# The first tiles of a mixture-of-experts layer: tile 0's rows and the late slots in other PSUM banks, and another order of VectorE's steps

### What is the reference?

```python
x = x + xattn(layernorm(x), ctx_1024, Wq, bq, Wk, bk, Wv, bv)
# ffn of layernorm(x), added to x:
topk_s, topk_i = jax.lax.top_k(softmax(xn @ gate_w + gate_b), 2)
wf = ...                                  # (1024, 8): the scores at the chosen places, 0 elsewhere
for i in range(8):
    wi = wf[:, i:i + 1]
    h = relu(xf * wi @ w1[i] + b1[i])     # 128 -> 512
    y = h @ w2[i] + b2[i]                 # 512 -> 128
    out = where(wi > 0, y, out)
```

### Which lines change?

Tile 0's rows are summed in bank 1 instead of bank 7, and the late slots in bank 3 instead of bank 1. With that, `layer2(0)` no longer waits for `add_b2(0)`; `layer2(1)` waits for it instead, and the second half of `layer1(1)`, which writes bank 3, waits for `late_rows`. On VectorE, `home_rows` moves behind two small steps (`f3`, `ftok`), `add_b2(0)` moves from ahead of `scale_rows(1)` to behind `relu_half(1)`, and `scale_rows(3)` from behind `relu_half(1)` to ahead of it. On TensorE, `turn_x(2)` moves one matmul forward within `layer1(1)`.

```diff
-        home_bank = bank[7][:, 0:D + 1]
+        home_bank = bank[1][:, 0:D + 1]
-        late_slot = bank[1][:, 0:5 * T].rearrange("p (k j) -> p k j", k=5)
+        late_slot = bank[3][:, P:P + 5 * T].rearrange("p (k j) -> p k j", k=5)
...
                 if j == 0:
-                    dve.wait_ge(b2_loaded, 16)
-                    add_b2(0)
                     scale_rows(1)
                     relu_half(0)
                 elif j == 1:
...
                     scale_rows(2)
                     late_table()
                     dve.wait_ge(xsT_ps, 2)
+                    scale_rows(3)
                     relu_half(1)
-                    scale_rows(3)
+                    dve.wait_ge(b2_loaded, 16)
+                    add_b2(0)
                     late_goals()
...
-            home_rows()
             settled(first_at)
             f3_at = step(dve.tensor_tensor(f3[:, :, :], chosen[:, 0:T, :], over_t(first[:, 0:E]), ALU.mult))
             settled(f3_at)
             ftok_at = step(dve.tensor_reduce(ftok[:, :], f3[:, :, :], AX_X, ALU.add))
+            home_rows()
             settled(ftok_at)
...
                 for c in part:
+                    if j == 1 and c == HALF:
+
+                        pe.wait_ge(late_src_ready, 1)
...
-                    if j == 1 and c == HALF - 1:
+                    if j == 1 and c == 0:
                         turn_x(2)
...
-                if j == 0:
+                if j == 1:
 
                     pe.wait_ge(xb2_ready, 1)
-                elif j == 1:
-
-                    pe.wait_ge(late_src_ready, 1)
-                else:
+                elif j >= 2:
                     pe.wait_ge(y_ready, j - 1)
```

### What did one profiled run look like?

How to read it: one execution, slowest core, us unless ns; L and a number is a source line. 1 busy time by engine, 2 the same in 40 slices (tenths; PEclk the granted TensorE clock), 3 DMA queues, 4 the chain that set the end, 5 groups by cost and what they waited for, 6 DMA issues and landing times.

```text
span 52.2 us, 1451 instructions
## 1 busy us (share of the span) xinstructions
PE 45.0 (86%) x457; PEld 42.1 (81%) x457; DVE 33.6 (64%) x176; ACT 22.4 (43%) x81; POOL 31.3 (60%) x71
## 2 busy tenths in 40 slices
PE   0999979999999999888988999999999999995000
PEld 0999757979999999677957998999999999984000
DVE  0008699618658969979899949985784885653000
ACT  4702147797957669900024252462363264510000
POOL 4730648972000797283877777777777777677520
PEclk9999999999999999999999999999999999999955
DMA  0399449999999999710962122657876561111110
GB/s 0 90 259 248 52 60 379 317 323 307 394 378 311 291 337 337 277 36 5 274 184 54 54 54 54 219 139 227 263 234 244 162 257 50 50 47 46 39 48 13
DMA packets 10616, 9.29 MB, mean 178 GB/s; under 512 B 1972, under 2 KB 8127, under 8 KB 10605
## 3 DMA queue, kind: packets, MB, share of 16 engines
q1 hardware_dynamic: 9080, 7.09, 44.9%
q0 software_dynamic: 640, 1.23, 8.5%
q10 hardware_dynamic: 885, 0.84, 4.7%
HBM read 6.29 MB, written 1.22 MB: 144 GB/s over the span
## 4 chain that ended last, share of the span: by engine, by line
PE 37%; DVE 17%; POOL 14%; issue 13%; DMA 7%; SPq 4%; POOLq 2%; ACT 1%; DVEq 0%; ACTq 0%
POOL out L400 12%; PE bank L1067 8%; DMA bq_sb<-in_L_xattn_bq 7%; PE bank L1096 5%; PE bank L939 4%; PE bank L980 4%; PE bank L1041 3%; DVE top_at L688 2%; PE bank L933 2%; POOL rstd L331 2%; POOLq L62 2%; PE bank L986 2%; PE bank L972 2%; DVE own_hot L728 1%; SPq L247 1%
## 5 line engine op out<-in xcount | busy, mean ns | idle before, releaser
L903 PE MATMUL bank<-ones_bf 128*128 128x128 bf16 x136 | 11.6, 245 | 1.2 <-POOL ones_bf L307 1.2
L400 POOL DMA_INDIRECT out<-y_sb,dst_row x10 | 9.9, 986 | 3.9 <-issue 2.9
L903 PEld LDWEIGHTS bank<-ones_bf 128*128 128x128 bf16 x136 | 10.5, 112 | 1.3 <-POOL ones_bf L307 1.2
L395 POOL DMA_INDIRECT gat<-token_rows,src_row x9 | 8.8, 980 | 3.3 <-issue 2.4
L331 POOL TENSOR_TENSOR rstd<-varp,half 128x4 f32<-128x4 f32 x4 | 4.1, 1032 | 8.5 <-DVE varp L653 5.2
L523 ACT COPY xsT<-bank 128x128 f32<-128x128 f32 x10 | 2.7, 265 | 14.1 <-PE bank L1058 14.1
L1067 PE MATMUL bank<-xsT,w_sb 128*128 128x128 f32 x56 | 7.7, 281 | 0.1
L1096 PE MATMUL bank<-w_sb,hT 128*128 128x128 f32 x56 | 7.6, 277 | 0.0
L1067 PEld LDWEIGHTS bank<-xsT,w_sb 128*128 128x128 f32 x56 | 6.9, 192 | 0.4 <-ACT xsT L523 0.2
L1096 PEld LDWEIGHTS bank<-w_sb,hT 128*128 128x128 f32 x56 | 6.9, 192 | 0.0
L817 DVE TENSOR_SCALAR hT<-bank,b1T 128x128 f32<-128x128 f32 x14 | 4.3, 346 | 2.8 <-PE bank L1067 2.8
(11 more groups left out here) (168 smaller groups left out, 86.9 us busy)
## 6 DMA issues: line engine op xcount, KB each, us to landing
w_sb<-in_L_ffn_w SPq DMA_DIRECT2D x9, 256.0 KB, 7.5
w_more<-w_sb SPq DMA_DIRECT2D x6, 256.0 KB, 2.9
w_sb<-in_L_ffn_w SPq DMA_DIRECT2D x1, 1024.0 KB, 8.6
w_sb<-in_L_ffn_w SPq DMA_DIRECT2D x1, 768.0 KB, 5.2
token_rows<-rows ACTq DMA_DIRECT2D x2, 276.0 KB, 4.9
x_sb<-in_x SPq DMA_DIRECT2D x2, 256.0 KB, 3.9
b_wide<-in_L_ffn_b SPq DMA_DIRECT2D x1, 512.0 KB, 8.1
b_more<-b_wide SPq DMA_DIRECT2D x3, 64.0 KB
```

Source lines behind the costliest of these rows:

```text
L395: pool.indirect_dma_start(gat[:, j, :], None, rows_dram, bass.IndirectOffsetOnAxis(src_row[:, j:j + 1], 0)).then_inc(gathered[j], 16)
L400: pool.indirect_dma_start(out_dram, bass.IndirectOffsetOnAxis(dst_row[:, j:j + 1], 0), y_sb[:, j, :], None, bounds_check=N - 1, oob_is_err ...
L903: pe.matmul(to[:, 0:P], ones_bf[:, :], ones_bf[:, :], start=True, stop=True)
```

### How fast was the old version?

| | us |
|---|---|
| median of 3 runs (lowest to highest) | 53.82 (53.55 to 54.03) |
| the profiled execution, its own time | 53.99 |
| its span in the trace | 52.2 |
| TensorE matmul busy | 45.0 (86%) |
| VectorE busy | 33.6 (64%) |
| GpSimd busy | 31.3 (60%) |
| ScalarE busy | 22.4 (43%) |

### What did the forecast say?

The prediction took TensorE, nearly gapless from tile 0's layer1, as the bound. Plus 0.1 us for the late slots and minus 0.15 for tile 3's turn gave about minus 0.05: 53.75 us, within 53.3 to 54.2.

### Faster or slower?

The edit saved 0.73% of the run time.

| | before | after |
|---|---|---|
| median of 17 runs, us | 53.94 (53.55 to 54.23) | 53.43 (53.13 to 53.91) |
| ratio, 95% interval | | 0.9927 (0.9903 to 0.9951) |
| profiled execution, us | 53.99 | 53.43 |
| span of the trace, us | 52.2 | 51.7 |

The change makes the kernel faster by 0.7% of 53.94 us, that is 0.39 us (0.26 to 0.52) by the ratio; the two medians are 0.51 us apart. The timeline of after follows, with the lines that answer to those shown of before: `src_row`, VectorE's small steps and tile 0's scaling, tile 0's layer1 (PE), the late slots' weight loads (PEld) and matmuls, then tile 0's bias sum, tile 3's turn, layer2 of tile 1, and the last tile's result and scatter.

A forecast was written before the change was run, and what follows sets the result against it.

The forecast's parts named there:

- The bound: TensorE runs nearly gapless from tile 0's layer1 to the last tile; only its waits between 26 and 33 us count.
- Tile 3's turn: On TensorE, it waited 0.15 us for its scaled rows; scaling them ahead of relu removes this: minus 0.15 us.
- Tile 2's turn: On TensorE, turning tile 2's rows earlier was claimed to remove no wait, so it had no term in the sum.
- The late slots: Their matmuls, held until 28.43 us by the late numbers, would now wait for tile 0's layer1, ending at 28.51: plus 0.1 us.
- The bias sum: Moving tile 0's sum frees 0.28 us of VectorE when TensorE doesn't wait for it; no gain counted.
- within 1%: Case that the whole kernel's time changes by no more than 1% either way; chance 0.80.
- no change: The prediction's reading of its sum for the whole kernel, about minus 0.05 us.
- The fear of late rows for tile 3: Tile 3's gathered rows land late, holding VectorE, tile 1's relu and layer2 some 0.4 us: 54.4 us; slower by over 1%, 0.10.

### Why was the prediction right in its range and wrong in its sum?

The main cause of the 0.39 us is two moves around the turns of tiles 2 and 3: tile 3's rows are scaled ahead of tile 1's relu, and tile 2's rows are turned one matmul sooner within layer1 of tile 1. With those two moves alone the kernel took 53.45 us instead of 53.75, ratio 0.9937 (0.9910 to 0.9963); with all the rest of the change and without them it took 53.75 us, ratio 1.0024 (0.9998 to 1.0051). The whole change, at 0.9927 (0.9903 to 0.9951), can't be told from the two moves alone. How their 0.34 us (by the ratio) divide was read from the trace alone (0.17 us for tile 2's turn, 0.20 for tile 3's); they were not run apart.

- The bound. The prediction held that TensorE is nearly without a gap from tile 0's layer1 to the end, and that only its waits between 26 and 33 us count. That stood: the last scatter starts 0.79 us after the last result in both traces, and what TensorE gained arrived.
- Tile 3's turn. Forecast: minus 0.15 us, because it waited that long for its scaled rows. Right in kind: with the scaling ahead of relu the idle time is gone. The size was a little small, as by the spacing of weight loads the wait had made layer2 of tile 1 start 0.20 us late.
- Tile 2's turn. Forecast: its move "removes no wait". This step failed. In the trace of before layer1 of tile 2 starts 0.04 us after ScalarE has copied tile 2's turned rows, and six weight loads that take 0.75 us without a wait took 0.92: 0.17 us of waiting that no row gives as idle time. After, the loads run on without a gap: 14 in 1.64 us, where 1.63 are due.
- The late slots. Forecast: the scaling 0.22 us later, and so plus 0.1 us, since the late slots would now wait for layer1. The first half was nearly right (layer1 of tile 0 started 0.16 us later; the forecast's own terms, 25.73 + 0.24 + 0.2, add up to 26.17 us and not to the 26.13 it gives), the second failed: the late slots' matmuls started 0.16 us sooner. The prediction took the modelled end of layer1's matmuls, 27.35 + 1.16 = 28.51 us, as the moment when TensorE would come free. In the trace of before that end is 28.29 us, 0.15 ahead of the late slots' matmuls, but the weight loads had ended at 27.13 + 0.97 = 28.10, and the row of the late slots' loads gives 0.33 us of idle time. After, these loads start at 27.95, 0.28 us ahead of the modelled end of layer1 (27.07 + 1.16 = 28.23). The Trainium skill says in "Perfetto Trace Analysis", section Identifying the Most-Contended Engine, that the busy share of matmuls is not a good measure of how close a kernel is to roofline, because pipelined instructions look smaller in the trace, and it takes the busy share of weight loads, beside another measure, instead. Read over to a single wait, which is a step of this document's, that means the 0.33 us of the weight loads and not the 0.15; the start of the late slots after agrees.
- The bias sum. Forecast: moved, it frees VectorE at a time "when TensorE doesn't wait for it". That held for the place it left and failed for the place it went to. Tile 0's rows now lie in the bank that tile 1's layer2 writes, so that layer2 has to wait for the sum that reads them, and the sum stands behind relu. In the trace after it ended 0.05 us before layer2 of tile 1 began, which was 0.17 us late. With the load of expert 0's weights held until tile 1's rows had landed, TensorE's idle time there was 0.42 us, ended by the sum; with the sum ahead of relu as well it was gone and the kernel took 53.44 instead of 53.65 us.

So the forecast sum, +0.1 - 0.15 = -0.05 us, should have been -0.16 - 0.17 - 0.20 + 0.17 = -0.36 us; the trace has -0.34 and the runs -0.39 (0.26 to 0.52). The range, 53.3 to 54.2 us, held the 53.43 us, and within 1% was the likeliest case. Yet "no change" was not what came: the gain is small but clear of the noise. That the range held is in part luck: it is 0.9 us wide where every single term is 0.2 or less, and two gains that the sum lacked were partly taken back by a wait that it lacked too. The fear of late rows for tile 3 was not borne out with the change itself: they were scaled at 29.95 us, ahead of relu at 30.75. It did come about, with a wait of 0.76 us, once expert 0's weights were loaded behind tile 1's rows.

What stays open: how often tile 1's rows come late. VectorE waited for them in three executions (0.21, 0.51, 0.42 us). In that of after they landed at 24.67 + 3.3 = 27.97 us, just as VectorE came to them (27.95), and held up nothing on TensorE. One trace for each kernel doesn't tell how much of this is in a median. It is the likeliest reason, not a shown one, why the late numbers ahead of tile 0's scaling, alone, gave only a ratio of 0.9986 (0.9954 to 1.0019), and why moving the bias sum ahead of relu in the changed kernel gave 0.9926 (0.9905 to 0.9946), no more than the change without it. So what the bias sum costs in the median of after is not shown.

### What carries over to other kernels?

On an engine whose work is pipelined, look for a wait in the spacing of its instructions as well as in the idle times that a view gives: six loads in 0.92 us where 0.75 are due were, by the trace, 0.17 of the 0.34 us that scaling tile 3's rows and turning tile 2's rows sooner brought. Where a buffer moves to another bank, go through who writes that bank next: the order that it took from tile 0 it laid on tile 1, and the step that releases it must come early in its engine's order. A gain at the front of a chain (0.16 us here) arrives only if the next input, here perhaps the rows that are gathered by DMA, is there sooner too.

### What did the runs show of the hardware?

A weight load holds up the rows that are gathered beside it. These windows of the changed kernel give busy time of each engine (PE, PEld, DVE, ACT, POOL) in each microsecond, then the granted clock, the DMA engines' busy share and GB/s, while two loads of 256 KB are under way:

```profile
25.00:26.00 1.00, 1.00 (x19) 0.92 (x16) 0.96 (x9) 0.00 (x0) 0.76 (x1) 1.00 0.92 287
26.00:27.00 1.00, 0.68 (x8) 0.42 (x6) 0.96 (x4) 0.25 (x1) 0.94 (x1) 1.00 1.01 282
27.00:28.00 1.00, 0.93 (x8) 0.94 (x9) 0.86 (x4) 0.20 (x2) 0.69 (x2) 1.00 0.40 84
```

And of the same kernel with the loads held back until tile 1's rows had landed:

```profile
25.00:26.00 1.00, 1.00 (x20) 0.95 (x17) 0.97 (x9) 0.00 (x0) 0.80 (x1) 1.00 0.00 0
26.00:27.00 1.00, 0.69 (x9) 0.42 (x6) 0.97 (x4) 0.22 (x1) 0.90 (x1) 1.00 0.35 79
...
29.00:30.00 1.00, 1.00 (x10) 0.90 (x9) 0.94 (x7) 0.27 (x1) 0.70 (x2) 1.00 0.88 264
30.00:31.00 1.00, 1.00 (x11) 1.00 (x10) 0.24 (x2) 0.85 (x3) 0.79 (x1) 1.00 0.97 291
```

The load's 0.92 to 1.01 of the DMA engines moved from 25 to 27 us to 29 to 31, and with it the delay moved from tile 1's rows to tile 3's, for which VectorE then waited 0.76 us. The gathers' times from issue to landing say it directly. Tile 1's gather took 2.8 us in both kernels with the load held back, and 3.1 to 3.9 us in the five others whose traces give it; tile 3's took 3.4 and 3.3 us with the load moved onto it, and 2.5 or 2.6 us without. It took longest where the load was issued closest ahead of it: 3.9 us with 0.35 us between the two issues, 3.8 with 0.84, 3.3 with 0.88, 3.1 with 1.01 and with 1.10. That is one execution for each kernel, and this spacing was not varied by itself. The loads are issued by SyncE and the gathers by GpSimd, on queues of their own. The Trainium skill states in "DMA: Bandwidth & Descriptors", section Issuing engines are not separate DMA queues, that transfers of all issuing engines run on the same 16 DMA engines and interleave; the landing times that moved along with the load agree with it.
